# Routing, scatter, experts and combination in five parts of twenty node tiles instead of two of fifty

**Trace summary.** One profiled execution on the slowest core, in us unless ns is written; L12 is line 12 of the kernel. 1 busy time (PEld: TensorE's weight loads), 2 busy tenths in 40 slices (PEclk: granted clock), 3 DMA queues, 4 the chain that ended last, 5 costly groups with the idle time before them and its releaser, 6 DMA issues. The chain is left out here.

```text
span 5878.7 us, 76991 instructions
## 1 busy us (share of the span) xinstructions
PE 3980.0 (68%) x19876; PEld 3219.7 (55%) x19877; DVE 2133.6 (36%) x5169; ACT 1199.6 (20%) x3338; POOL 3863.5 (66%) x4557
## 2 busy tenths in 40 slices
PE   5766666666666666656777766776676507999980
PEld 4655555555555555445555555555555407998970
DVE  7731222222222222134555555555555312223332
ACT  2240000000000000012223222322232103433430
POOL 2137777777777777757777777777777574324337
PEclk9856666666666666557777777778777558999995
DMA  2142222222222222222333333333333444434445
GB/s 79 44 135 74 74 74 76 74 74 76 75 74 76 75 74 77 61 70 84 88 91 91 89 88 90 92 88 88 90 92 88 128 114 121 120 98 134 138 114 154
DMA packets 455860, 534.81 MB, mean 91 GB/s; under 512 B 127948, under 2 KB 388619, under 8 KB 455531
## 3 DMA queue, kind: packets, MB, share of 16 engines
q0 software_dynamic: 157696, 269.98, 16.5%
q1 hardware_dynamic: 298088, 263.89, 15.3%
HBM read 374.50 MB, written 158.55 MB: 91 GB/s over the span
## 5 line engine op out<-in xcount | busy, mean ns | idle before, releaser
L701 POOL DMA_INDIRECT gathered_rows<-g_table,idx x3328 | 3167.8, 952 | 982.7 <-issue 956.1
L715 PE MATMUL bank<-onehot,gathered_rows 128*128 128x128 f32 x6656 | 1930.6, 396 | 1353.6 <-DMA gathered_rows<-g_table,idx 1311.4
L715 PEld LDWEIGHTS bank<-onehot,gathered_rows 128*128 128x128 f32 x6656 | 1340.9, 256 | 1947.7 <-DMA gathered_rows<-g_table,idx 1642.2
L760 DVE TENSOR_TENSOR aggT<-aggT,bank 128x128 f32 x416 | 120.1, 289 | 2013.4 <-PE bank L715 2013.4
L737 DVE TENSOR_TENSOR onehot<-bank,dstT 128x2048 f32<-128x2048 f32 x208 | 476.3, 2290 | 1.3 <-issue 0.3
L1090 PE MATMUL bank<-work,gathered_rows 128*128 128x125 f32 x3456 | 425.0, 277 | 0.1
L1105 PE MATMUL bank<-aggT,work 128*125 x1728 | 408.4, 379 | 0.0
L1090 PEld LDWEIGHTS bank<-work,gathered_rows 128*128 128x128 f32 x3456 | 406.2, 193 | 1.2 <-ACT work L1116 0.9
L1338 PE MATMUL bank<-Wqkv,work 128*125 128x256 f32 x800 | 341.8, 605 | 0.0
L1105 PEld LDWEIGHTS bank<-aggT,work 128*125 128x125 f32 x1728 | 307.9, 188 | 36.6
L1124 ACT ACTIVATE work<-bank,gathered_rows 128x125 f32<-128x125 f32 x864 | 244.0, 366 | 309.3 <-PE bank L1090 309.3
(11 more groups left out here) (188 smaller groups left out, 4688.9 us busy)
## 6 DMA issues: line engine op xcount, KB each, us to landing
gathered_rows<-g_table,idx POOLq DMA_INDIRECT x3328, 2.5
work<-xnT_tiles SPq DMA_DIRECT2D x200, 125.0 KB, 2.1
expert_in_rows<-zeros SPq DMA_DIRECT2D x98, 250.0 KB
work<-expert_in_rows SPq DMA_DIRECT2D x108, 224.0 KB
expert_out_rows<-onehot SPq DMA_DIRECT2D x108, 224.0 KB
xnT_tiles<-gathered_rows SPq DMA_DIRECT2D x100, 125.0 KB
work<-in_x SPq DMA_DIRECT2D x50, 224.0 KB
work<-in_x SPq DMA_DIRECT2D x100, 112.0 KB
```

Source lines behind the costliest of these rows:

```text
L701: nc.gpsimd.indirect_dma_start(self.rows[:, k, :], None, table, bass.IndirectOffsetOnAxis(ap=idx[par][:, e:e + 1], axis=0)).then_inc(got[k ...
L715: mm = nc.tensor.matmul(window[w][:, 0:G], self.rows[:, k, :], onehot[par][:, e, :], start=(e % WIN == 0), stop=(e % WIN == WIN - 1))
L760: nc.vector.tensor_tensor(at, at, window[w][:, 0:G], ALU.add).then_inc(added, 1)
```

**Starting point.**

| | before |
|---|---|
| median of 3 runs | 5880.05 us (5879.07 to 5883.24) |
| the profiled execution | 5880.53 us, span 5878.7 us |
| mean granted TensorE clock (share of full speed) | 0.732 |
| busy: PE, PEld, DVE, ACT, POOL | 68%, 55%, 36%, 20%, 66% |
| DMA queue of GpSimd (software_dynamic) | 269.98 MB, 16.5% of 16 engines' span |
| DMA queue of the sync engine (hardware_dynamic) | 263.89 MB, 15.3% |

**Task.**

```python
    xn = _layernorm(x, axis=-1)
    x = x + _L0_gnn_ref(xn, ..., edge_index) + _L0_mix_ref(xn[None], ...)[0]
    x = x + _L0_ffn_ref(_layernorm(x, axis=-1)[None], ...)[0]

    def _L0_ffn_ref(x, Wg, bg, W1, b1, W2, b2):
        ...
        gate_scores = x @ Wg + bg
        _, idx = jax.lax.top_k(gate_scores, K)          # K = 2 of E = 8
        mask = jax.nn.one_hot(idx, E, dtype=x.dtype).sum(axis=-2)
        ...
        h = jax.nn.gelu(jnp.einsum('td,edh->teh', xf, W1) + b1[None], approximate=False)
        y = jnp.einsum('teh,ehd->ted', h, W2) + b2[None]
        out = jnp.einsum('ted,te->td', y, mf)
```

**Modification.** The parts become a list, five of 20 node tiles, each with 2 x 20 + 8 = 48 slot tiles. Routing 1 still has scatter 0 beside it, routings 2 to 4 run alone, each as its own phase. In experts k both the scatter of part k + 1 and the combination of part k - 1 run beside the experts, the scatter first; the combination of the last part runs alone. The loops of these phases are written out in full (`in_order`, `beside`) instead of running as loops on the engines. `KeyValueSums` no longer zeroes two slot tiles at each node tile, but all slots after its last node tile, one transfer for each part. The buffers of `Scatter` and `Combine` no longer share memory, so that both can be at work at once.

```diff
@@ -30,6 +30,7 @@
 LAG = 5
 LEAD = 8
 ROWS16 = 112
+PART_TILES = [20, 20, 20, 20, 20]
...
@@ -126,6 +127,13 @@
...
...
+
+    def in_order(self, stages, tiles, ring):
+
+        for k in range(tiles + max(lag for lag, _ in stages)):
+            for lag, stage in stages:
+                if 0 <= k - lag < tiles:
+                    stage(k - lag, (k - lag) % ring, (k - lag) // ring)
...
@@ -211,13 +219,14 @@
...
...
-        self.PARTS = 2
-        self.NTP = NT // self.PARTS
-        self.STP = 2 * self.NTP + NE
-        assert self.NTP % 2 == 0 and self.STP % 4 == 0
-        self.eid = self.sb("tile_expert", [1, self.PARTS * (self.STP // 2) * 4], I32)
-        self.d_xs = [self.dram(f"expert_in_rows{k}", [self.STP * P, C]) for k in range(self.PARTS)]
-        self.d_ys = [self.dram(f"expert_out_rows{k}", [self.STP * P, C]) for k in range(self.PARTS)]
+        first = [sum(PART_TILES[:p]) for p in range(len(PART_TILES))]
+        self.parts = list(zip(first, PART_TILES))
+        self.slot_tiles = [2 * tiles + NE for tiles in PART_TILES]
+        self.slot_pairs = [sum(self.slot_tiles[:p]) // 2 for p in range(len(PART_TILES))]
+        assert sum(PART_TILES) == NT and all(tiles % 2 == 0 for tiles in PART_TILES)
+        self.eid = self.sb("tile_expert", [1, sum(self.slot_tiles) // 2 * 4], I32)
+        self.d_xs = [self.dram(f"expert_in_rows{k}", [n * P, C]) for k, n in enumerate(self.slot_tiles)]
+        self.d_ys = [self.dram(f"expert_out_rows{k}", [n * P, C]) for k, n in enumerate(self.slot_tiles)]
...
@@ -893,8 +902,9 @@
     def route(self, part, mover=None):
...
...
-        nc, NE, NT, ST = self.nc, self.NE, self.NTP, self.STP
-        nodes = slice(part * NT, (part + 1) * NT)
+        nc, NE, ST = self.nc, self.NE, self.slot_tiles[part]
+        first_tile, NT = self.parts[part]
+        nodes = slice(first_tile, first_tile + NT)
...
@@ -913,9 +923,9 @@
             @block.sync
             def _(sp):
                 if mover:
-                    self.pipeline(sp, mover.sync_stages(1, 2), mover.pairs, 2)
+                    self.in_order(mover.sync_stages(1), mover.pairs, 1)
                     mover.sync_end(sp)
-                else:
+                elif part == 0:
                     self.load_W2(sp, 0, NE)
                     sp.wait_ge(self.W2_in, 16)
...
@@ -1012,16 +1022,35 @@
 
             @block.vector
...
...
-                if stages := mover.vector_stages(1, 2):
-                    self.pipeline(dve, stages, mover.pairs, 2)
-
-
-    def experts(self, part, mover):
-
-
-
-        nc, C, ST, NE, H = self.nc, self.C, self.STP, self.NE, self.H
-        PER = 4
+                if stages := mover.vector_stages(1):
+                    self.in_order(stages, mover.pairs, 1)
+
+
+    def beside(self, movers, kind, stages, tiles, ring):
+
+
+
+        pairs = sum(mover.pairs for mover in movers)
+        per = max(1, tiles // pairs) if pairs else 1
+        jobs, at = [], 0
+        for mover in movers:
+            made = mover.sync_stages(per) if kind == "sync_stages" else mover.vector_stages(per)
+            jobs += [(at * per + lag, stage, mover.pairs) for lag, stage in made]
+            at += mover.pairs
+        ends = [tiles + lag for lag, _ in stages] + [first + n * per for first, _, n in jobs]
+        for k in range(max(ends)):
+            for first, stage, n in jobs:
+                if k >= first and (k - first) % per == 0 and (k - first) // per < n:
+                    stage((k - first) // per, 0, 0)
+            for lag, stage in stages:
+                if 0 <= k - lag < tiles:
+                    stage(k - lag, (k - lag) % ring, (k - lag) // ring)
+
+    def experts(self, part, movers):
+
+
+
+        nc, C, ST, NE, H = self.nc, self.C, self.slot_tiles[part], self.NE, self.H
         HC = H // 128
         s = {k: self.sem(f"p8_{part}_{k}") for k in ("turned", "xT", "W1", "h", "hT", "y", "kept")}
         RX = 8
@@ -1038,11 +1067,10 @@
         WE = self.WE
 
...
 
-        last = (mover.pairs * PER) // RX * RX
-
         def expert_ids(engines, r):
+            at = (self.slot_pairs[part] + r) * 4
             return nc.values_load_multi_w_load_instructions(
-                self.eid[0:1, ds((r + part * (ST // 2)) * 4, 4)], engines=engines, min_val=0, max_val=NE - 1,
+                self.eid[0:1, at:at + 4], engines=engines, min_val=0, max_val=NE - 1,
                 skip_runtime_bounds_check_because="a count of experts, held below their number when made")[1]
 
         with nc.Block() as block:
@@ -1058,14 +1086,16 @@
                     if slot % 2 == 0:
...
+                for mover in movers:
+                    mover.sync_end(sp)
 
             @block.gpsimd
             def _(pool):
-                mover.gpsimd(pool)
+                for mover in movers:
+                    mover.gpsimd(pool)
 
             @block.tensor
             def _(pe):
@@ -1105,7 +1135,7 @@
...
-                self.pipeline(pe, [(0, turned), (1, hidden), (2, output)], ST, RX)
+                self.in_order([(0, turned), (1, hidden), (2, output)], ST, RX)
...
-                self.pipeline(act, [(0, keep_turned), (1, gelu)], ST)
+                self.in_order([(0, keep_turned), (1, gelu)], ST, 2)
...
-                self.pipeline(dve, [(0, weights), (2, keep)] + mover.vector_stages(PER, RX), ST, RX, last)
+                self.beside(movers, "vector_stages", [(0, weights), (2, keep)], ST, RX)
...
-    def __init__(self, k, part, name):
-        self.k, self.part, self.name = k, part, name
-        self.pairs = k.NTP // 2
-        self.first = part * k.NTP
+    def __init__(self, k, parts, name):
+        self.k, self.name = k, name
+        self.todo = [(part, first + i) for part in parts for first, tiles in [k.parts[part]] for i in range(0, tiles, 2)]
+        self.pairs = len(self.todo)
         self.x_in, self.indirect, self.stored = ([k.sem(f"{name}_{n}{b}") for b in range(2)] for n in (
             "x_in", "indirect", "stored"))
         self.indexed = k.sem(name + "_indexed")
-
-        self.take = k.carve(k.onehot[1][:, :, :].rearrange("p a b -> p (a b)"))
-        self.take_more = k.carve(k.rows_flat[:, 2 * k.WE:])
         small = k.carve(k.work[:, 4000:4200])
-        self.idx = [small(4)[0:P].bitcast(I32).rearrange("p (k b) -> p k b", b=2) for _ in range(2)]
+        self.idx = [small(4)[0:P].bitcast(I32).rearrange("p (k b) -> p k b", b=2) for _ in range(4)]
...
 class KeyValueSums:
@@ -1313,14 +1340,12 @@
         if live(n, 0, self.k.NT - 2):
             sp.wait_ge(self.s["v"], n + 1)
             self.load(sp, n + 2, par)
-            self.k.zero_slots(sp, par, r * 2, 2)
 
     def sp_end(self, sp):
         k = self.k
-        done = k.NT - 2
-        for part in range(k.PARTS):
-            k.zero_slots(sp, part, done, k.STP - done)
-        sp.wait_ge(k.slots_zeroed, 16 * (done + k.PARTS))
+        for part, tiles in enumerate(k.slot_tiles):
+            k.zero_slots(sp, part, 0, tiles)
+        sp.wait_ge(k.slots_zeroed, 16 * len(k.slot_tiles))
...
@@ -1851,13 +1876,15 @@
         k.end_phase()
         k.route(0)
         k.end_phase()
-        k.route(1, Scatter(k, 0))
-        k.end_phase()
-        k.experts(0, Scatter(k, 1))
-        k.end_phase()
-        k.experts(1, Combine(k, 0, out))
-        k.end_phase()
-        k.move_alone(Combine(k, 1, out))
+        for part in range(1, len(PART_TILES)):
+            k.route(part, Scatter(k, [0]) if part == 1 else None)
+            k.end_phase()
+        last = len(PART_TILES) - 1
+        for part in range(last + 1):
+            k.experts(part, ([Scatter(k, [part + 1])] if part < last else []) +
+                      ([Combine(k, [part - 1], out)] if part else []))
+            k.end_phase()
+        k.move_alone(Combine(k, [last], out))
```

More of the change, by code:

```diff
@@ L994, in _ @@
                 step(v.tensor_reduce(eidf, pastv, AX.X, ALU.add))
-                eid = self.eid[0:1, part * (ST // 2) * 4:(part + 1) * (ST // 2) * 4]
+                eid = self.eid[0:1, self.slot_pairs[part] * 4:(self.slot_pairs[part] + ST // 2) * 4]
                 step(v.memset(eid, 0))
@@ L1060, in store @@
                         move_rows(sp, self.pair_rows(self.d_ys[part], n), yb2[slot // 2], y_st[slot // 2])
-                self.pipeline(sp, mover.sync_stages(PER, RX) + [(0, load), (RX - 1, store)], ST, RX, last)
+                self.beside(movers, "sync_stages", [(0, load), (RX - 1, store)], ST, RX)
                 for b in range(RX // 2):
                     sp.wait_ge(y_st[b], 32 * len(range(2 * b, ST, RX)))
-                mover.sync_end(sp)
+                for mover in movers:
+                    mover.sync_end(sp)
             @block.gpsimd
             def _(pool):
-                mover.gpsimd(pool)
+                for mover in movers:
+                    mover.gpsimd(pool)
             @block.tensor
@@ L1160, in __init__, with slots_of @@
         self.indexed = k.sem(name + "_indexed")
```

(80 more changed lines are left out.)

**Predicted.** Experts bound by TensorE, routing by a VectorE chain, lone movements by GpSimd's indirect transfers. Zeroing 233 + routings 37 - scatter 100 - last combination 96 + experts 120 + late sums 10 = +204 us: 6084 us, range 6040 to 6130.

**Effect.** Change in run time: +4.4%.

The changed kernel takes 6141.68 us, the median of four runs (6138.57 to 6146.85), against 5879.92 us for the kernel before: a ratio of 1.0443 with a 95% interval of 1.0431 to 1.0456. It is 262 us slower. The forecast was 6084 us, with a range of 6040 to 6130.

A forecast was written before the change was run, and what follows sets the result against it.

The forecast's parts named there:

- The main cause: End of the first aggregation: zeroing all 240 slot tiles (30.72 MB) at 121 GB/s, all exposed, costs +233 us.
- taking it out of the aggregation gains nothing: First aggregation: GpSimd's gathers set its pace, so removing the zeroing from it gains nothing.
- The smaller parts: Routings, scatter alone and last combination: +37 us, -100 us and -96 us.
- the two-fold cut of movements that run alone: Scatter alone and last combination: fewer pairs run with nothing beside them, -100 us and -96 us.
- its term of +37 for three more routings: Routings: three more at about 14 us with 20 columns, one shorter than its 20.4 us, +37 us.
- both movements beside the experts for 10 us: Expert phases: two movements of ten pairs need about 140 us of GpSimd in 190; late first sums cost +10 us.
- the 120 that were forecast: Experts: 24 more slot tiles cost 90 us and three more phases of filling and draining 30 us, together +120 us.
- The rival: Later-combination experiment: movements overload GpSimd or DMA engines, phases stay at 215 us, time at 6142 us; no chance given.
- The strongest way to the other side: Zeroing over all 16 DMA engines costs +65 us; with other costs lower, time near 5870 us; chance of faster 0.02.

**Why the prediction had the direction and missed the size.**

**The main cause, and it was forecast.** The changed kernel is 262 us slower mainly because it zeroes all 240 slot tiles (30.72 MB) in five transfers after the last step of the first aggregation. They move at 121 GB/s and nothing else runs: the second aggregation starts at 2787.9 us instead of 2556.6 us, 231 us later, where the prediction had put 233. It took the rate from the 20 tiles that the kernel before zeroed in the same place. With the zeroing alone put back beside the aggregation the kernel took 5893.75 us, where the kernel before took 5883.93 us, and GpSimd issued 1197 gathers in 1500 us, as the kernel before does with 1198: zeroing costs nothing there that can be seen. The prediction was also right that taking it out of the aggregation gains nothing: the queue comes to the end of it at 2529.4 us instead of 2530.8 us.

**The smaller parts hold.** The prediction put the two-fold cut of movements that run alone, against three more routings, at -63 us for routings with scatter and -96 us for the last combination; the traces show -66 and -98 (its term of +37 for three more routings is +36 by its own numbers, 3 x 14 - 6.4). The second aggregation did not change (2126.4 and 2126.9 us).

**The step that failed: both movements beside the experts for 10 us.** The prediction counted GpSimd's time for 20 pairs, about 140 us in a phase of 190, and allowed 10 us in all for sums that come late. The experts grew by 196 us instead of 130. Of that, 24 more slot tiles and three more phases are the 120 that were forecast (the phases with a single movement last 190 and 188 us); the rest, about 76 us, is 25 us in each of the three phases with both movements. The prediction looked at the engine that moves and not at the queue that all loads go through. With half the slot tiles for each pair, the combination's store stands two slot tiles behind its sum in the sync queue instead of four. The queue stops there until VectorE has got to the sum (46.7 us of such waits in one phase), and then until the store has landed, and the loads of expert rows, which depend on neither, stand behind. The waits as such do no harm: in the kernel before they were 100.4 us in its phase with a combination, 4.0 us a pair against 4.7 us, and TensorE waited for rows 0.1 us in all behind the start. What was lost is how far the queue is ahead of TensorE when it stops. TensorE waited for expert rows seven times in the phase, the start included, instead of once; it was idle 16.6 us longer, and behind some of these waits its clock was lower (0.83 in one stretch of 20 us, and 1.00 before it), so that the same 1248 matmuls took 8.4 us more. With only the combination's stores and loads put two slot tiles later in that queue, so that expert rows are loaded further ahead, the three phases fell from 215 us to 194, 196 and 194 us, and the kernel took 6082.79 us. The rival, that the two movements ask too much of GpSimd or of the DMA engines, falls with that: the same work was done faster.

**The strongest way to the other side did not happen, and was overrated.** It had the large transfers spread over all DMA engines and write at 350 GB/s. They did not: 0.34 of the engines' time, as before. With the transfers laid out over 80 partitions instead of 125 the share rose to 0.76 to 0.97, but the zeroing still took 145 us and the kernel 6033.77 us, since even at a share of 0.97 they moved 262 GB/s.

**What the split itself is worth.** With the zeroing put back beside the aggregation and the combination's stores and loads two slot tiles later, the kernel takes 5828.9 us, 0.9% less than the kernel before (0.9892 to 0.9925). Of the 52 us between the two spans, 22.5 us are not the split: the kernel before zeroes its last 20 tiles alone at the end of the first aggregation, and with all zeroing beside it that is gone too. The split is worth about 32 us, 0.5%, by the stretches of the traces; no run has the kernel before with that tail alone taken away. Its saving of about 165 us in the stretches with no experts is mostly spent on the experts, which take 133 us more for 24 more slot tiles, three more phases to fill and drain, and 2 to 6 us that remain in each phase with both movements; what causes those last few microseconds was not tested.

**What to carry to other kernels.**

A background transfer that costs nothing beside a phase with another limit costs its full time once it is moved to the end of that phase; price it by its bytes and the rate that the same kind of transfer shows in the trace, and look at how much of the DMA engines that rate uses. When jobs are packed more densely beside a main loop, count for the issuing queue too how far it runs ahead: an in-order queue that waits for a sum or a store holds back every load behind it, however idle the engines are. Where a split brings both a gain and such a cost, undoing the cost alone shows the gain, but look in the trace at what the undoing brings of itself (here 22.5 of 52 us).

**What the runs showed that was not expected.**

The layout of a transfer over partitions and rows set its rate: 125 partitions of 48 rows moved at 121 GB/s with a DMA share of 0.34, 80 partitions of 75 rows, with the same bytes in rows of 1 KB, at 199 to 262 GB/s with a share of 0.76 to 0.97. The rate did not grow with the share: as an estimate, rate over share, 356 GB/s for a full share in the first case and 262 to 270 in the second. Short waits cost TensorE twice, once idle (16.6 us more in a phase) and once in slower matmuls behind them (8.4 us), but not behind every wait: 16 matmuls took 3.62 us behind one of 4.50 us, and the usual 1.95 us behind one of 3.23 us.
